# Edge sums accumulated onto the transposes of z in a fused graph layer and expert layer

**Profiler page.** The page is one execution under the profiler, slowest core; times in us unless marked ns, Lnnn a source line. Parts: engine busy times, 40 slices in busy tenths (PEclk is TensorE's granted clock), DMA queues, the critical chain, the costliest instruction groups (busy, mean ns, idle before and its releaser), DMA issues.

```text
span 695.8 us, 14509 instructions
## 1 busy us (share of the span) xinstructions
PE 635.4 (91%) x3671; PEld 550.3 (79%) x3672; DVE 564.8 (81%) x1890; ACT 348.6 (50%) x698; POOL 397.4 (57%) x879
## 2 busy tenths in 40 slices
PE   4552478999999999999999999999999999999986
PEld 4530367888888888888888888888888888888874
DVE  7867699888878888878888887887887888887764
ACT  2115364656556566545555555554554544544531
POOL 2978466665666665665555555555555555555441
PEclk9585599999999999999999999999999999999999
DMA  7277333534434443432332332332332332331111
GB/s 181 95 208 233 107 118 97 158 130 140 148 121 136 167 136 130 153 127 94 120 104 91 121 105 91 110 117 91 110 117 91 107 117 93 104 120 49 40 38 48
DMA packets 45251, 81.12 MB, mean 117 GB/s; under 512 B 10183, under 2 KB 10184, under 8 KB 45220
## 3 DMA queue, kind: packets, MB, share of 16 engines
q1 hardware_dynamic: 43620, 75.55, 34.3%
q0 software_dynamic: 1600, 5.24, 2.6%
HBM read 49.47 MB, written 31.31 MB: 116 GB/s over the span
## 4 chain that ended last, share of the span: by engine, by line
PE 84%; POOL 7%; DVE 4%; issue 2%; SPq 2%; DMA 0%; ACT 0%; DVEq 0%; ACTq 0%; POOLq 0%
PE bank L833 68%; PE bank L827 5%; PE bank L858 5%; POOL xg L508 3%; PE bank L818 3%; PE bank L875 2%; PE bank L876 1%; POOL w2L L494 1%; SPq L368 1%; POOL w_nat L515 1%; DVE g_stats L1049 1%; DVE st L1026 1%; POOL rstd L489 1%; DVE both L1194 0%; POOL g_rstd L482 0%
## 5 line engine op out<-in xcount | busy, mean ns | idle before, releaser
L833 PE MATMUL bank<-wH,split 128*128 128x512 f32 x632 | 212.5, 397 | 0.0
L833 PE MATMUL bank<-w1H,split 128*128 128x296 f32 x632 | 145.5, 304 | 3.7 <-DVE split L1143 3.7
L833 PEld LDWEIGHTS bank<-wH,split 128*128 128x128 f32 x632 | 119.6, 189 | 25.9 <-issue 0.3
L833 PE MATMUL bank<-wL,split 128*128 128x512 f32 x316 | 125.3, 397 | 0.0
L833 PEld LDWEIGHTS bank<-w1H,split 128*128 128x128 f32 x632 | 109.1, 193 | 8.2 <-issue 4.5
L678 ACT ACTIVATE both<-bank,dis 128x512 f32<-128x512 f32 x79 | 54.4, 688 | 113.1 <-PE bank L833 113.1
L546 POOL TENSOR_TENSOR both<-both,xr 128x512 f32<-128x512 f32 x79 | 101.9, 1290 | 2.3 <-ACT both L678 2.3
L489 POOL TENSOR_TENSOR rstd<-ve,half 128x1 f32<-128x1 f32 x158 | 88.1, 557 | 12.3
L833 PE MATMUL bank<-w1L,split 128*128 128x296 f32 x316 | 90.0, 303 | 0.0
L652 ACT ACTIVATE ex<-top 128x1 f32<-128x1 f32 x79 | 23.3, 295 | 132.7 <-DVE top L1161 132.7
L685 ACT ACTIVATE w_nat<-both,shift,rstd 128x512 f32<-128x512 f32 x79 | 64.4, 816 | 34.7 <-DVE shift L1112 34.6
(11 more groups left out here) (174 smaller groups left out, 1403.7 us busy)
## 6 DMA issues: line engine op xcount, KB each, us to landing
win<-edge_rows SPq DMA_DIRECT2D x79, 258.0 KB, 2.7
xr<-in_x_dram SPq DMA_DIRECT2D x78, 256.0 KB, 2.7
out_dram<-both SPq DMA_DIRECT2D x78, 256.0 KB, 2.0
edge_rows<-staged SPq DMA_DIRECT2D x20, 516.0 KB, 3.0
w_nat<-in_L_gnn_W_dram SPq DMA_DIRECT2D x1, 1024.0 KB, 6.1
w_nat<-in_L_ffn_W_dram SPq DMA_DIRECT2D x4, 128.0 KB
w_nat<-in_L_ffn_W_dram SPq DMA_DIRECT2D x1, 512.0 KB
xg<-in_x_dram,csrc POOLq DMA_INDIRECT x20, 3.7
```

Of the source, the lines that this page charges most:

```text
L833: last = mm(out, l, r, start=(i == 0), stop=(i == len(groups) - 1))
```

**Old kernel.**

| | before |
|---|---|
| time, median of 3 runs | 697.41 us |
| the profiled execution's span | 695.8 us |
| TensorE matmuls busy | 635.4 us (91%), 3671 instructions |
| TensorE busy from 260 to 650 us | 390.0 of 390.0 us |
| VectorE busy, whole span / 260 to 650 us | 564.8 us (81%) / 324.5 us |
| ScalarE, GpSimd busy | 348.6, 397.4 us |
| share of TensorE in the chain that ended last | 84% |
| the addition on VectorE (line 1127) | 79 times, 683 ns each, 53.9 us |
| granted TensorE clock, mean | 0.958 |

**Task.**

```python
# x: 10000 x 512 f32; 12500 edges (src, dst), self loops among them
# graph layer, on h = layernorm(x)
h = h @ W.T + b
out = segment_sum(norm[:, None] * h[row], col, num_segments=n)
x = x + relu(out)
# expert layer, on x = layernorm(x): gate, top 2 of 8 experts, shared expert
logits = x @ Wg + bg
h = relu(x @ W1 + b1); y = h @ W2 + b2            # 8 experts of 32 hidden units
out = sum(comb * y) + 0.5 * (relu(x @ Ws1 + bs1) @ Ws2 + bs2)
x = x + out
```

**Modification.** The window is the stationary operand of four matmuls of 128 columns, the one-hot matrix the moving one. Each comes behind the transpose of the same quarter of z and accumulates onto it in PSUM. VectorE's addition and its two semaphores go, and T1 writes two banks in turn. The edge sum stands in T1's place of its own step instead of one step ahead.

```diff
-        pT, pW, pZ, pH, pO = bank[0], bank[1], bank[2], bank[3], bank[4]
+        pT, pW, pZ, pH, pO = [bank[0], bank[7]], bank[1], bank[2], bank[3], bank[4]
-        pS = bank[7]
...
 def load_window(t, staging):
     if t.at_least(3):
-        sp.wait_ge(s_sum, t.number(1 - 3))
+        sp.wait_ge(s_t1, t.number(1 - 3))
...
 def high1(t):
-    nc.scalar.copy(aH[:, t.c % 2, :], pT[:]).then_inc(s_aH, 1)
+    nc.scalar.copy(aH[:, t.c % 2, :], pT[t.c % 2][:]).then_inc(s_aH, 1)
...
-def edge_sums(t, general):
-    if t.at_least(1):
-        pe.wait_ge(s_all, t.number())
...
-        pe.wait_ge(s_hotw, t.number(1))
-        mm(pS[:], hot[:, t.c % 3, :], win[:, t.c % 3, 0:D], start=True, stop=True).then_inc(s_sum, 1)
-def T1(t):
-    pe.wait_ge(s_all, t.number(1))
-    if t.at_least(1):
-        pe.wait_ge(s_aH, t.number())
-        pe.wait_ge(s_aL, t.number())
-    for c in range(DC):
-        last = pe.transpose(pT[:, c * P:(c + 1) * P], z[:, t.c % 2, c * P:(c + 1) * P], ident)
-    last.then_inc(s_t1, 1)
+def T1(t, general):
+    q, slot = t.c % 2, t.c % 3
+    pe.wait_ge(s_z, t.number(1))
+    if t.at_least(2):
+        pe.wait_ge(s_aH, t.number(-1))
+        pe.wait_ge(s_aL, t.number(-1))
+    turned = [pT[q][:, c * P:(c + 1) * P] for c in range(DC)]
...
+        pe.wait_ge(s_hotw, t.number(1))
+        for c in range(DC):
+            mm(turned[c], z[:, q, c * P:(c + 1) * P], ident, is_transpose=True, start=True, stop=False)
+            last = mm(turned[c], win[:, slot, c * P:(c + 1) * P], hot[:, slot, :], start=False, stop=True)
+        last.then_inc(s_t1, 1)
...
-def add_sums(t):
-    q = t.c % 2
-    dve.wait_ge(s_sum, t.number(1))
-    dve.wait_ge(s_z, t.number(1))
-    v.tensor_tensor(z[:, q, :], pS[:], z[:, q, :], ALU.add).then_inc(s_all, 1)
...
 def low1(t):
-    v.tensor_tensor(aL[:, q, :], pT[:], aH[:, q, :].bitcast(F32), ALU.subtract).then_inc(s_aL, 1)
+    v.tensor_tensor(aL[:, q, :], pT[q][:], aH[:, q, :].bitcast(F32), ALU.subtract).then_inc(s_aL, 1)
```

More of the change, by code:

```diff
@@ L255, in build @@
         s_spare = sem("spare"); s_scale = sem("x_scale"); s_shift = [sem("x_shift"), sem("x1_shift")]
-        s_z = sem("z_ready"); s_sum = sem("edge_sums_done"); s_all = sem("sums_added"); s_hotw = sem("window_onehot"); s_t1 = sem("T1_done")
+        s_z = sem("z_ready"); s_hotw = sem("window_onehot"); s_t1 = sem("T1_done")
         s_aH = sem("aH_ready"); s_aL = sem("aL_ready"); s_w = sem("W_done"); s_rl = sem("relu_ready"); s_x1 = sem("x1_ready")
@@ L441, in step @@
                             load_x(s)
-                        general_windows(s) if general else load_window(s, staging and s.c % 2 == 0)
+                        if not general:
+                            load_window(s, staging and s.c % 2 == 0)
+                    if general and s.back(1).exists():
+                        general_windows(s.back(1))
                     if s.back(STORE_LAG).exists():
@@ L804, in _ @@
             pe.wait_ge(s_wtL, DC)
-            def edge_sums(t, general):
-                if t.at_least(1):
-                    pe.wait_ge(s_all, t.number())
+            def T1(t, general):
[5 more added lines that the diff above has]
+                turned = [pT[q][:, c * P:(c + 1) * P] for c in range(DC)]
                 if general:
-                    mm(pS[:], zeros_b[:], iota4[:].rearrange("p n j -> p (n j)"), start=True, stop=False)
+                    mm(pT[q][:], zeros_b[:], iota4[:].rearrange("p n j -> p (n j)"), start=True, stop=False)
+                    for c in range(DC):
+                        mm(turned[c], z[:, q, c * P:(c + 1) * P], ident, start=False, stop=False)
@@ L812, in edge_sums @@
                     with pe.Fori(0, GEN_WINDOWS) as w:
                         pe.wait_ge(s_ghot, t.number() * GEN_WINDOWS + w + 1)
-                        mm(pS[:], hot[:, 0, :], win[:, 0, 0:D], start=False, stop=False).then_inc(s_gused, 1)
-                    mm(pS[:], zeros_b[:], iota4[:].rearrange("p n j -> p (n j)"), start=False, stop=True).then_inc(s_sum, 1)
+                        for c in range(DC):
+                            last = mm(turned[c], win[:, 0, c * P:(c + 1) * P], hot[:, 0, :], start=False, stop=False)
@@ L816, in edge_sums @@
+                        last.then_inc(s_gused, 1)
+                    mm(pT[q][:], zeros_b[:], iota4[:].rearrange("p n j -> p (n j)"), start=False, stop=True).then_inc(s_t1, 1)
                 else:
                     pe.wait_ge(s_hotw, t.number(1))
-                    mm(pS[:], hot[:, t.c % 3, :], win[:, t.c % 3, 0:D], start=True, stop=True).then_inc(s_sum, 1)
-            def T1(t):
-                pe.wait_ge(s_all, t.number(1))
-                if t.at_least(1):
-                    pe.wait_ge(s_aH, t.number())
-                    pe.wait_ge(s_aL, t.number())
-                for c in range(DC):
-                    last = pe.transpose(pT[:, c * P:(c + 1) * P], z[:, t.c % 2, c * P:(c + 1) * P], ident)
-                last.then_inc(s_t1, 1)
+                    for c in range(DC):
+                        mm(turned[c], z[:, q, c * P:(c + 1) * P], ident, is_transpose=True, start=True, stop=False)
+                        last = mm(turned[c], win[:, slot, c * P:(c + 1) * P], hot[:, slot, :], start=False, stop=True)
@@ L889, in program @@
                     mm(pW[:, 0:P], zeros_b[:], zeros_b[:], start=True, stop=True).then_inc(s_gused, 1)
-                edge_sums(Tile(None, 0), general)
                 def step(s, staging):
@@ L898, in step @@
                     if s.exists():
-                        T1(s)
+                        T1(s, general)
                     if s.back(S_T3).exists():
@@ L903, in step @@
                         T2(s.back(S_T2))
-                    if s.back(-1).exists():
-                        edge_sums(s.back(-1), general)
                     if s.back(S_W).exists():
@@ L1202, in program @@
                         edge_scale(g)
-                    general_onehots(t0)
                 else:
@@ L1206, in program @@
                     window_onehot(Tile(None, 1))
-                add_sums(t0)
                 def step(s, staging):
-                    if general and s.back(-1).exists():
-                        general_onehots(s.back(-1))
+                    if general and s.exists():
+                        general_onehots(s)
                     g = s.back(S_GATE)
@@ L1224, in step @@
                         low1(s)
-                    if s.known() and s.c == 0:
-                        add_sums(s.back(-1))
                     if g.exists():
@@ L1252, in step @@
                         hidden(g)
-                    if s.back(-1).exists() and s.at_least(1):
-                        add_sums(s.back(-1))
                     if not general and s.known() and s.c in LATE_SCALE:
```

**Predicted.** The prediction took TensorE, without idle time in the steady part at 7.51 us per tile, to bound the kernel. 697.4 + 15.8 (four narrow matmuls for one wide) - 2.5 (start) = 710.7, say 711 us; range 703 to 752.

**Effect.** The edit cost 1.2% of the run time.

The changed kernel took 706.06 us (median of 4 runs, 703.8 to 707.01), the kernel before 697.67 us in the same comparison; the ratio is 1.0115, 95% interval 1.0086 to 1.0144. That is 1.2% slower, some 8 us. The profiled execution of the changed kernel spans 704.5 us, 8.7 us more than that of before, and its mean granted clock is 0.956 (0.958 before).

What follows compares the result with a forecast made beforehand.

Steps and rivals of the forecast that it cites:

- VectorE's addition and the doubled bank are off the path: In the steady part VectorE is busy about 6.2 of 7.51 us; dropping its 683 ns addition or doubling the bank shortens no step.
- the narrow matmuls are bound by their loads of weights, not by columns: On TensorE, each 128-column matmul needs its own weights, so it takes 0.109 us, not the 0.058 us of columns alone.
- The price of a narrow matmul: On TensorE, 0.109 us each from the transposes' spacing; four cost 0.44 us, 0.20 more per tile, 15.8 us for 79 tiles.
- The gain at the start: In the first tiles, 2.5 us given back as the wait through VectorE's addition goes and VectorE is relieved.
- The round trip through VectorE: In the first one or two tiles, the 1.6 us from edge sum through addition to transposes goes.
- The exchange: On TensorE's path, one 512-column matmul (0.24 us) becomes four of 128 columns (0.44 us): 15.8 us more over 79 tiles.
- The rival of a slow rate at few columns: On TensorE, a 128-column matmul takes 0.233 us like one of 512; 0.69 more per tile, near 750 us; four in ten inside "slower".
- The way to the other side: On TensorE, weight loads hide fully, spacing is 0.058 us, only the start's gain is left: 694 us; about 5%.

**Why the prediction was right in direction and near in size.**

The prediction was 711 us, slower; measured were 706.06 us against 697.67, 8 us slower where 13.3 were forecast. The range, 703 to 752 us, held it.

**The main cause of the measured outcome** is TensorE's extra time per tile. One matmul of 512 columns, which cost 0.23 us of a step, became four of 128 columns, which cost 0.35 us together, on an engine that has no gap. The step grew from 7.509 to 7.627 us, and 71 full steps make 8.4 of the 8.7 us between the profiled executions. With the one 512-column matmul put back, and all else of the change kept, the step was 7.51 us and the kernel took 696.6 us; with the four left out and nothing in their place, the step was 7.28 us and the kernel took 680.5 us.

**That VectorE's addition and the doubled bank are off the path** was right for the full steps. VectorE is relieved of 48.6 us, and with the matmul put back the step is what it was. In the first tiles the path does run through VectorE, as told below.

**That the narrow matmuls are bound by their loads of weights, not by columns** was right as far as columns go. With each cut to 64 columns, the step stayed at 7.63 us. That it is the load, and not a fixed price per matmul, fits but is not shown, as no run changed the width of a load. The Trainium skill, page "TensorE: Matmul & The Clock Gate", section "LDWEIGHTS (loading the stationary operand)", puts a load at the number of its columns over 1.2, in ns, and says that the contraction dimension doesn't count; for 128 columns that is an estimate of 107 ns. The trace agrees where the narrow matmuls follow one another, at 105 ns each. In the changed kernel it doesn't: four transposes and four narrow matmuls, eight loads, take 0.76 us, 95 ns each, and there the measurement decides.

**The price of a narrow matmul was mis-sized.** The prediction took 0.109 us, the spacing of transposes in a row, and so 0.44 us for four and 0.20 more per tile, 15.8 us. Measured were 87 ns each, 0.35 us for four, 0.118 more per tile. The changed kernel puts each between two transposes, and a pair of a transpose and a narrow matmul takes 0.20 us, less than two transposes in a row (0.22). With the four behind the four transposes instead, writing another bank, they cost 105 ns each, the step was 7.70 us, and the kernel took 712.0 us: there the predicted price of 0.109 us nearly holds, and the step grows by 0.19 us where 0.20 was forecast. The step that failed was to price an alternating stream by a uniform one.

**The gain at the start, 2.5 us, did not come.** The round trip through VectorE did go: the first matmul by W starts at 79.01 us instead of 82.30, and the second tile's at 83.56 instead of 87.80. VectorE's scale of the fourth tile, on the chain of waits, starts at 85.45 us instead of 87.20, 1.75 us earlier. Yet the first full step starts no earlier, and at 126 us the changed kernel is 0.3 us late. GpSimd's first 128 x 512 addition had moved further, from 87.73 to 85.39 us. It now lay on VectorE's scale and shift of the fourth tile, which grew from 0.16 and 0.22 us to 1.24 and 1.33 us and ended at 88.05 instead of 87.62, so that the 1.75 us were gone and 0.4 more. That this pair was free of GpSimd before was luck: the addition began 0.11 us behind it, and one tile on, the kernel before has the same collision. When GpSimd waited for VectorE in the second and third step, the fourth tile's pair was short and ended 2.1 us earlier, the full steps began 3.0 us earlier, and the kernel took 703.6 us (ratio 1.0075 instead of 1.0115). Some 1.1 of these 3.0 us come from the fifth tile's scale, 1.22 us long in the changed kernel and 1.23 in the kernel before, and are no part of what the change lost. So the shorter way was worth 1.75 us at the fourth tile where 2.5 had been taken, and a collision of 2.2 us, which the prediction didn't look for, took it. TensorE also ran a part of the start at the lower of its two levels, 1.2 GHz: the granted clock was 0.56 from 90 to 95 us and 0.75 from 95 to 100 us, where before it was 1.00 in both; it fell within an idle time of 3.17 us that ended at 93.12. With GpSimd delayed it was as low, 0.53 and 0.79, and the full steps still began 3.0 us earlier, so the clock doesn't explain these. How much it costs against the kernel before, the runs don't separate.

**The two misses have opposite signs.** The exchange was priced 7.4 us too high (15.8 against 8.4), the start 2.8 us too low (-2.5 against +0.3). They cancel in part, which leaves 4.6 us of the 5 between 711 and 706: by luck the total came nearer than the price of the narrow matmuls.

**The rival of a slow rate at few columns**, with 0.233 us for a matmul of 128 columns and near 750 us, is out: they cost 87 ns, and with half the columns the step stays at 7.63 us.

**The way to the other side**, loads that hide fully and 694 us, is out too: by columns alone the four would cost 0.23 us, and the kernel without them was 0.35 us per step faster.

**What to carry to other kernels.**

On an engine without gaps, count matmuls with weights of their own as well as columns: a wide matmul of 0.23 us split into four became 0.35 us, and narrower ones of 64 columns cost the same. Work saved on an engine with slack doesn't pay for it in the full steps. Price a narrow matmul in the mix in which it will stand, for between transposes it cost 87 ns and in a row, into another bank, 105. When a shorter way moves the first tiles forward, look at which operations of VectorE then meet a long one of GpSimd: here 0.11 us had kept them apart.

**What the runs showed of the hardware that was not expected.**

- Two VectorE operations on 128 x 1 elements, 0.16 and 0.22 us alone, lasted 1.24 and 1.33 us beside GpSimd additions of 128 x 512, each to within 0.02 us of the addition's end.
- Narrow matmuls with loads of 128 columns cost 87 ns each between transposes, whether they have 128 or 64 columns, and 105 ns in a row into another bank.
- The granted clock at the pipeline's end makes a further 1.5 us between profiled executions. In all three of the kernel before, the changed one and the one with GpSimd delayed, TensorE sits idle for 1.85 us there (before the matmul at 675.21, 683.89 and 680.91 us) with 0.71 us of work in the 2.5 us up to that point. Behind it the clock was 0.67 in the first two and 1.00 in the third, and the interval from the transposes of the hidden units ahead of the idle time to the next such was 7.65, 7.66 and 6.13 us. Why the same idle time lowers the clock once and not another time, the traces don't show.
